# Routing of a mixture of experts: fronts two chunks ahead, experts chosen on logits, wide one-hot comparisons, four weight buffers

### Which function is being tuned?

```python
x = x + 0.5 * ffn(layernorm(x))
x = x + memory_scan(layernorm(x))        # untouched by the change
x = x + 0.5 * ffn(layernorm(x))

def ffn(flat):                           # E = 8 experts, TOP_K = 2, D = 256, hidden 512
    router_probs = softmax(flat @ router_w + router_b)
    topk_probs, topk_idx = top_k(router_probs, 2)
    weights = zeros_like(router_probs).at[arange(T)[:, None], topk_idx].add(topk_probs)
    shared_out = gelu(flat @ sw1 + sb1) @ sw2 + sb2
    expert_out = gelu(flat @ rw1[e] + rb1[e]) @ rw2[e] + rb2[e]      # for each e
    return shared_out + sum_over_e(expert_out * weights)
```

### What does the change do?

Fronts run two chunks ahead of the tiles that use them, with four sets of small buffers. GpSimd computes the scale and shift of a front, and in the first feed-forward the low halves of fronts 1 to 7. The choice of experts works on shifted logits instead of probabilities; one exponential per feed-forward, for both halves, gives the weights. The row one-hots of the first half stay on GpSimd, those of the second half become two wide VectorE comparisons, and the half-tile one-hots become wide comparisons over 16 columns of tokens at once. The weights go through four buffers instead of two, with the attention weights last, during the routed tiles. The order of the engines' programs around the shared tiles is rewritten.

```diff
-        row_of = [half(w).rearrange("p (i b) -> p i b", b=128) for w in (dyn[:, 12288:14336], dyn[:, 8192:10240])]
+
+        def row_of(n, b):
+            at = 12288 if b == 0 else 6144 if n == 0 else 8192
+            return half(dyn[:, at:at + 2048]).rearrange("p (i b) -> p i b", b=128)
...
-        stage = [b2[:, 0:1024], b2[:, 1024:2048]]
+        lg = dyn[:, 17408:18432]
...
+        def stage(k, i):
+            if k == NU:
+                return dyn[:, 10240 + i * 1024:11264 + i * 1024]
+            return b2[:, i * 1024:(i + 1) * 1024] if ring(k) == 0 else dyn[:, 8192 + i * 1024:9216 + i * 1024]
...
-                        sp.wait_ge(w_lo.sem, w_lo.at(k - 1, i + 1))
+                    if k == NU:
+                        sp.wait_ge(tok_ps.sem, tok_ps.at(0))
+                    elif k > 1:
+                        sp.wait_ge(w_lo.sem, w_lo.at(k - 2, i + 1))
+                    done = stage_ld[ring(k)][i]
...
+                    if n == 0 and i == 1:
+                        sp.wait_ge(w_lo.sem, w_lo.at(NU - 1))
                         sp.dma_start(b2[:, :], consts_in[:, C_B2:C_BLK]).then_inc(c_b2.sem, 16)
...
+                    if n == 0 and i == 4:
+                        load_weights(NU)
                         sp.dma_start(csc[:, :], consts_in[:, C_BLK:C_END]).then_inc(c_sc.sem, 16)
...
             load_x(0)
             load_weights(0)
-            for M in range(1, NM):
+            load_x(1)
+            load_weights(1)
+            for M in range(2, NM):
                 load_x(M)
...
             for M in range(NM):
                 front_out(0, M)
                 if M == 0:
-                    load_weights(1)
-                elif M == 3:
                     load_weights(2)
-                elif M >= 5:
-                    load_weights(M - 2)
-            for k in range(6, NU + 1):
+                elif M == 6:
+                    load_weights(3)
+            for k in range(4, NU):
                 load_weights(k)
             routed(0)
...
-            def front_rstd(f):
+            def front_scale(f):
+                i = f % 4
                 pool.wait_ge(ln_mv.sem, ln_mv.at(f))
-                pool.tensor_tensor(f_ve[f % 2], mv[:, f % 2, :, 1], ln_eps, ALU.add).then_inc(ln_ve.sem, 1)
-                pool.wait_ge(ln_ve.sem, ln_ve.at(f))
-                pool.tensor_tensor(f_rs[f % 2], f_ve[f % 2], neg_half, ALU.pow).then_inc(ln_rs.sem, 1)
-
-            def row_one_hots(n, b):
-                pool.wait_ge(rt.sem, rt.at(2 * n + b))
-                if n == 0 and b == 0:
-                    pool.wait_ge(c_in.sem, c_in.at(0))
+                if f >= 4:
+                    pool.wait_ge(ln_xn.sem, ln_xn.at(f - 4))
+                pool.tensor_scalar(f_ve[i], mv[:, i, :, 1], LN_EPS, SX ** -2, ALU.add, ALU.mult).then_inc(ln_sc.sem, 1)
+                pool.wait_ge(ln_sc.sem, ln_sc.at(f, 1))
+                pool.tensor_tensor(f_rs[i], f_ve[i], neg_half, ALU.pow).then_inc(ln_sc.sem, 1)
+                pool.wait_ge(ln_sc.sem, ln_sc.at(f, 2))
+                pool.tensor_tensor(f_mr[i], mv[:, i, :, 0], f_rs[i], ALU.mult).then_inc(ln_sc.sem, 1)
+                pool.wait_ge(ln_sc.sem, ln_sc.at(f, 3))
+                pool.tensor_tensor(f_nb[i], none, f_mr[i], ALU.subtract).then_inc(ln_sc.sem, 1)
+
+            def front_low(f):
+                pool.wait_ge(xh_ok.sem, xh_ok.at(f))
+                pool.tensor_tensor(xhl(f)[:, :, 1, :], xnf(f), xhl(f)[:, :, 0, :], ALU.subtract)\
+                    .then_inc(xl_pool.sem, 1)
+
+            def row_one_hots(n):
+                pool.wait_ge(rt.sem, rt.at(2 * n))
+                tok = cst[:, C_TOK:C_TOK + NCOL]
                 for k in range(2):
                     for i in range(BT):
-                        last = pool.tensor_scalar(row_of[b][:, k * BT + i, :], io, brow[:, k, b * BT + i:b * BT + i + 1],
-                                                  None, ALU.is_equal)
+                        last = pool.tensor_scalar(row_of(n, 0)[:, k * BT + i, :], io, brow[:, k, i:i + 1],
+                                                  tok[:, i:i + 1], ALU.is_equal, ALU.mult)
                 last.then_inc(b_ok.sem, 1)
...
-            for M in range(NM):
-                front_rstd(M)
-            for b in range(2):
-                row_one_hots(0, b)
+            for f in range(4):
+                front_scale(f)
+            pool.wait_ge(c_in.sem, c_in.at(0))
+            for f in range(1, NM):
+                front_low(f)
+                if f + 3 < NM:
+                    front_scale(f + 3)
+            row_one_hots(0)
...
             def tokens(n):
+                pe.wait_ge(b_ok.sem, b_ok.at(n))
                 for b in range(2):
-                    pe.wait_ge(b_ok.sem, b_ok.at(n, b + 1))
                     for i in range(2 * BT):
-                        if i % BT == 0:
-                            pe.wait_ge(a_ok.sem, a_ok.at(n, 2 * b + i // BT + 1))
-                        last = pe.matmul(ps_tok, row_of[b][:, i, :], half_of[b][:, i, :],
+                        if b == 0 and i == 0:
+                            pe.wait_ge(a_ok.sem, a_ok.at(n, 2))
+                        elif b == 1 and i % BT == 0:
+                            pe.wait_ge(a_ok.sem, a_ok.at(n, 5 + i // BT))
+                        last = pe.matmul(ps_tok, row_of(n, b)[:, i, :], half_of[b][:, i, :],
                                          start=b == 0 and i == 0, stop=b == 1 and i == 2 * BT - 1)
                 last.then_inc(tok_ps.sem, 1)
...
-            for M in range(NM):
-                router(0, M)
-                if M == NB + 1:
+            router(0, 0)
+            for u in range(2 * BEFORE[0]):
+                next_tile(u)
+                if 1 <= u <= 3:
+                    router(0, u)
+                elif u == 5:
+                    router(0, 4)
                     positions(0)
-                if M < BEFORE[0]:
-                    for h in range(2):
-                        next_tile(shared_at(0, M, h))
-            positions(1)
+                elif u == 6:
+                    router(0, 5)
+                elif u == 7:
+                    router(0, 6)
+                    router(0, 7)
+                elif u == 9:
+                    positions(1)
             tokens(0)
...
             router(1, NM - 2)
+            positions(2)
             pe.wait_ge(pq_ok.sem, pq_ok.at(NM - 1))
-            for M in range(BEFORE[1]):
-                for h in range(2):
-                    next_tile(shared_at(1, M, h))
-                if M == 0:
+            for u in range(2 * BEFORE[1]):
+                next_tile(PER + u)
+                if u == 1:
                     router(1, NM - 1)
-                    positions(2)
-                elif M == 1:
+                elif u == 2:
                     positions(3)
-                elif M == 2:
-                    tokens(1)
+            tokens(1)
             for i in range(NTILE):
...
-            def router_exp(q):
-                act.wait_ge(rt.sem, rt.at(q, 4))
-                act.activation(lg[:, 1, :, :], lg[:, 0, :, :], ACT.Exp).then_inc(ex_ok.sem, 1)
+            def router_exp(n):
+                act.wait_ge(rt.sem, rt.at(2 * n + 1, 9))
+                act.activation(lg[:, 384:672], lg[:, 0:288], ACT.Exp).then_inc(ex_ok.sem, 1)
...
-            for M in range(NM):
-                front_high(0, M)
-                if M == 0:
-                    split_weights(0)
-                if 1 <= M <= BEFORE[0]:
-                    hidden(shared_at(0, M - 1, 0))
-                    hidden(shared_at(0, M - 1, 1))
-                if M == 3:
-                    split_weights(1)
-                elif M == NB:
+            front_high(0, 0)
+            split_weights(0)
+            front_high(0, 1)
+            split_weights(1)
+            for u in range(2 * BEFORE[0]):
+                hidden(u)
+                if u + 2 < NM:
+                    front_high(0, u + 2)
+                else:
+                    split_weights(u - 4)
+                if u == 10:
                     router_exp(0)
-                elif M >= 5:
-                    split_weights(M - 3)
-            router_exp(1)
-            for k in range(5, NU + 1):
-                split_weights(k)
+            split_weights(8)
             for i in range(NTILE):
                 hidden(routed_at(i))
+                if i == 5:
+                    split_weights(NU)
...
-            for M in range(BEFORE[1]):
-                for h in range(2):
-                    hidden(shared_at(1, M, h))
-                if M == 0:
-                    router_exp(3)
+            for u in range(2 * BEFORE[1]):
+                hidden(PER + u)
+                if u == 3:
+                    router_exp(1)
...
             def choose(n, b, part):
                 q = 2 * n + b
-                step = steps_of(rt, q, (0, 4, 12)[part])
+                step = steps_of(rt, q, (0, 7)[part])
                 at = slice(b * BT, (b + 1) * BT)
```

(234 more changed lines are left out.)

53 lines of the change are left out of this document (20 added, 33 removed).

### What did one profiled run look like?

One profiled execution on the slowest core, in us unless ns is written; L12 is line 12 of the kernel. 1 busy time (PEld: TensorE's weight loads), 2 busy tenths in 40 slices (PEclk: granted clock), 3 DMA queues, 4 the chain that ended last, 5 costly groups with the idle time before them and its releaser, 6 DMA issues.

```text
span 1355.7 us, 23846 instructions
## 1 busy us (share of the span) xinstructions
PE 1134.1 (84%) x7836; PEld 857.2 (63%) x7836; DVE 755.9 (56%) x1786; ACT 675.5 (50%) x1477; POOL 447.3 (33%) x556
## 2 busy tenths in 40 slices
PE   3971199999976999999999999898776999999860
PEld 2860188888864565555655554475665888888750
DVE  4567734343445668878878756245477434343453
ACT  5763155555533656646656645355352555555420
POOL 1007733433132313313313100012168433331476
PEclk9985599999987999999999999899797999999885
DMA  7334399878621111101101100445272565774344
GB/s 261 94 103 147 114 208 222 221 213 209 123 94 43 47 32 46 48 27 51 48 16 48 32 16 16 125 94 124 63 280 43 138 158 147 157 147 112 94 144 151
DMA packets 202852, 151.00 MB, mean 111 GB/s; under 512 B 156145, under 2 KB 184434, under 8 KB 201970
## 3 DMA queue, kind: packets, MB, share of 16 engines
q1 hardware_dynamic: 188818, 111.83, 30.6%
q0 software_dynamic: 13632, 37.24, 10.9%
q10 hardware_dynamic: 288, 0.42, 0.1%
HBM read 65.57 MB, written 46.66 MB: 83 GB/s over the span
## 4 chain that ended last, share of the span: by engine, by line
PE 70%; DVE 9%; POOL 8%; DMA 5%; ACT 5%; issue 3%; SPq 0%; POOLq 0%; DVEq 0%; ACTq 0%
PE ps L654 18%; PE ps L746 6%; PE ps L747 6%; PE ps L748 6%; PE ps L727 6%; PE ps L728 6%; PE ps L729 6%; PE ps L866 4%; PE ps L899 4%; PE ps L925 4%; POOL dyn L571 3%; POOL dyn L544 3%; DMA dyn<-dyn 3%; PE ps L933 1%; ACT dyn L1006 1%
## 5 line engine op out<-in xcount | busy, mean ns | idle before, releaser
L1289 DVE SCALAR_TENSOR_TENSOR dyn<-dyn 128x512 f16<-128x512 f32 (+1 forms) x236 | 170.7, 728 | 298.0 <-ACT dyn L1006 298.0
L1045 ACT ACTIVATE dyn<-ps,cst 128x256 f32<-128x256 f32 x440 | 182.4, 465 | 263.4 <-PE ps L729 228.0
L746 PE MATMUL ps<-ov_hi,dyn 128*128 (+1 forms) x880 | 243.5, 277 | 30.2 <-DVE dyn L1289 30.1
L727 PE MATMUL ps<-dyn,ov_hi 128*128 128x256 f16 x880 | 244.4, 278 | 18.6 <-DMA dyn<-dyn 18.5
L728 PE MATMUL ps<-dyn,ov_hi 128*128 128x256 f16 x880 | 244.4, 278 | 0.0
L729 PE MATMUL ps<-dyn,ov_lo 128*128 128x256 f16 x880 | 244.2, 277 | 0.0
L747 PE MATMUL ps<-ov_hi,dyn 128*128 (+1 forms) x880 | 243.6, 277 | 0.0
L748 PE MATMUL ps<-ov_lo,dyn 128*128 (+1 forms) x880 | 243.4, 277 | 0.0
L559 POOL DMA_INDIRECT dyn<-xd,token x156 | 153.7, 985 | 235.4 <-DMA dyn<-dyn 198.3
L571 POOL DMA_INDIRECT dyn<-yg,gidx x128 | 128.6, 1005 | 116.5 <-DMA yg<-dyn 75.6
L1006 ACT ACTIVATE dyn<-dyn 128x512 f16<-128x512 f32 (+1 forms) x236 | 155.4, 659 | 17.0 <-DVE dyn L1568 2.6
(11 more groups left out here) (207 smaller groups left out, 1778.2 us busy)
## 6 DMA issues: line engine op xcount, KB each, us to landing
yg<-dyn SPq DMA_DIRECT2D x78, 256.0 KB
b<-w_experts SPq DMA_DIRECT2D x18, 512.0 KB, 4.7
spill_hi<-ov_hi SPq DMA_DIRECT2D x9, 512.0 KB, 3.9
spill_lo<-ov_lo SPq DMA_DIRECT2D x9, 512.0 KB, 4.7
x<-x_in SPq DMA_DIRECT2D x8, 512.0 KB, 8.9
xd<-dyn SPq DMA_DIRECT2D x8, 512.0 KB, 3.6
qd<-b SPq DMA_DIRECT2D x8, 512.0 KB, 2.6
xd<-ov_lo SPq DMA_DIRECT2D x8, 512.0 KB, 4.2
```

Of the source, the lines that this page charges most:

```text
L727: pe.matmul(dst, we_hi[:, w], moving(0, c), start=c == 0, stop=False)
L746: pe.matmul(dst, hh(u)[:, k, tok], we_hi[:, w], start=k == 0, stop=False)
L1045: act.activation(gel[:, k, :], P[(u % 2) * 2 + g][:, (k % 2) * TR:(k % 2 + 1) * TR], ACT.Gelu, scale=1.0 / (SX * SW), bias=cst[:, bass.ds( ...
L1289: return dve.scalar_tensor_tensor(dst, src, scale, hi, ALU.mult, ALU.subtract)
```

### How fast was the old version?

| | before |
|---|---|
| median of 3 runs | 1359.05 us (1358.21 to 1359.27) |
| profiled execution | 1358.32 us, span 1355.7 us |
| PE busy | 1134.1 us (84%) |
| VectorE (DVE) | 755.9 us (56%) |
| ScalarE (ACT) | 675.5 us (50%) |
| GpSimd (POOL) | 447.3 us (33%) |

### Faster or slower?

Faster: a run takes 1.8% less time than it did.

The changed kernel takes 1334.18 us (median of 4 runs, 1331.63 to 1338.24) against 1359.14 us before (1358.21 to 1359.27): a ratio of 0.9817, 95% interval 0.9803 to 0.9832, or 24.9 us less. The profiled execution is the longest of the four, 1338.24 us with a span of 1336.4 us, so its span lies only 19.3 us under that of before (1355.7); what the three faster executions did otherwise, no profile shows.

The account below looks back on a forecast made before the run. The prediction took TensorE's wait before the routed tiles, for token tables that VectorE and GpSimd build step after step, as the bound. It summed 1359 - 29 (first feed-forward) - 4 (second) = 1326 us, 8 times in 10 between 1305 and 1343.

Parts of the forecast that it names:

- The first feed-forward: 29 us forecast: Before the first feed-forward's routed tiles: they start near 143 instead of about 171.5 us, about 29 us gained.
- the price of ScalarE's waits for weights: Last two shared tiles, first feed-forward: ScalarE's splits wait for loads some 6 us at each, so tiles end at 112.
- the 100 that the forecast had added up for VectorE without waits: First feed-forward's shared tiles: VectorE's tiles 25 us, splits 12, choices and places 16, fronts 18, gaps; end near 100 us.
- 34 less some overlap: Behind first feed-forward's shared tiles: splits, comparisons, places, weights, wide passes, token matmuls, gathers, transposition; 112 + 34, near 143 us.
- They run as before, so the gain should last.: First feed-forward's routed tiles: 48 matmuls per tile, 186 in 20 us, still bound by TensorE, so the gain lasts.
- The narrow comparisons: First feed-forward's wait before the change: 64 small half-tile comparisons, 0.37 us each, 24 us with issue.
- The wide ones: Behind first feed-forward's shared tiles: six wide half-tile passes on VectorE, 8.7 us.
- Half as many row comparisons: GpSimd in the second feed-forward: half as many comparisons need about 21 us and start earlier.
- GpSimd's low halves of the fronts: Seven fronts of 128 x 1024, unpriced: with a fuller ScalarE they might stretch shared tiles by some 35 us.
- The second feed-forward: 4 us forecast: Second feed-forward: GpSimd's comparisons shrink but gathers stand uncovered; routed tiles start near 1046 instead of 1050 us, 4 us gained.
- The bad case: Shared tiles stretched some 35 us eat the first gain, uncovered gathers cost 10 us in the second: 1370 us; slower 0.04.

### Why was the prediction right in its direction and range, and too high in its gain?

**The measured cause.** The 24.9 us come mostly from the first feed-forward. There choices (now on logits), weight splits and fronts were put between the shared tiles, and the weights went through four buffers, the attention weights later. In the profiles VectorE's way from the last shared tile to the table of tokens fell from 50.9 to 24.5 us, and the way from the table to the first routed tile from 18.1 to 9.8 us; 16.4 us were lost again because the shared tiles end later. With all of this and the old one-hot comparisons kept, the kernel took 1343.99 us, a ratio of 0.9869 to the kernel before, 17.8 us of gain, and the first routed tile started at 155.5 instead of 171.5 us. The four buffers with the later attention weights, put alone into the kernel before, gave a ratio of 0.9966, 4.7 us. The order, the choice on logits and the fronts were not run apart from the buffers, so their share is what is left. The new one-hots alone gave 0.9987, 2 us, and about 7 us on top of the rest (0.9869 to 0.9817).

**The direction and the time.** 1326 us was forecast, 1334.18 measured, inside the range of 1305 to 1343; "faster" was right. The gain was forecast as 33 us and is 24.9. The profiled execution, the slowest of four, shows 19.3 us, and the terms below are read from it.

**The first feed-forward: 29 us forecast, 18.3 us in the profile.** The step that failed is the price of ScalarE's waits for weights. The forecast saw that the loads follow VectorE's weight splits and that ScalarE's splits, placed between its tiles, wait for the loads. It set some 6 us for each of the last two shared tiles, so that these would end at 112 us. The trace has 8.4 and 9.7 us, 18.0 instead of 12, and VectorE's last low half of a shared tile ends at 118.9 us. That the waits were the term is shown: with VectorE's splits one place earlier in its program, and the same work, ScalarE waited 3.7 us for weights before the last shared tile, which ended at 101.9 us, near the 100 that the forecast had added up for VectorE without waits; the first routed tile started at 135.4 us and the kernel took 1319.39 us.

The other 3 us are behind the shared tiles. From 112 to 143 us the forecast left 31 us there, 34 less some overlap; it took 34.3 (118.9 to 153.2). That the 34 itself came out is partly luck. Three splits stand ahead of the table and not two (6.8 us instead of 5), and gathers and transposition took 9.8 us with the copy of the table, not 8; on the other side the token matmuls, put at 2 us, ran beside the last of these splits.

**"They run as before, so the gain should last."** This was said of the routed tiles, and it failed too, by less. From the first matmul to the start of the last result the 39 routed tiles took 212.0 us before and 217.2 us after in the profiled runs. Before, TensorE never waits inside them. After, it waits 0.9 and 2.0 us, each time for a transposition, and right behind the second wait its granted clock falls: the mean from 223 to 233 us is 0.86, part of it at 1.2 and the rest at 2.4 GHz, and TensorE runs 81 matmuls in these 10 us instead of some 93. In the kernel before the clock stays at 1.00 from 181 us to the end of these tiles. The two waits and the lower clock make up most of the 5.2 us. Moving the attention weights, constants and spills away from the first routed tiles did not cure it (219 us). One thing goes with it in every profile: where the first routed tile starts 15.5 to 18 us behind the token table, so that the next tiles are gathered by then, the routed tiles take 212 us; where it starts 8.8 to 9.8 us behind, 213.6 to 219 us. No run tested that by itself, so why the transpositions come late stays open.

**The narrow comparisons.** VectorE's 64 small half-tile comparisons were put at 24 us before the change, 64 times the mean of one; the chain of waits has 9.3 + 9.1 = 18.4. The price was no term of the sum. The wide ones were priced well (8.7 forecast, 8.3 measured), so replacing narrow by wide saved 10 us and not 15 on VectorE, and the row comparisons that VectorE took over cost 4.4 of them. In the new order the narrow ones take only 15.1 us, so there the table gained 2.7 us from the new one-hots (143.42 against 146.15).

**GpSimd.** Half as many row comparisons were forecast at 21 us, at the price of the old ones. They took 31.8 us in the first feed-forward and 33.9 in the second. The new form, which multiplies by the token as well, takes 0.79 us with VectorE idle where the old took 0.60, and single ones take up to 5.5 us beside VectorE's wide passes. It did no harm in the changed kernel, where they start early enough. In the kernel before it is one of two reasons why the one-hots alone brought almost nothing: there 32 comparisons took 42.9 us, where 64 had taken 42.2. The other is that the first transposition still stood behind SyncE's weight loads, until 167.3 us. GpSimd's low halves of the fronts, which the forecast feared, took 2.1 to 2.6 us each and stretched no tile by tens of us.

**The second feed-forward: 4 us forecast, 5.3 us measured** from the memory's last output to the first routed result, and 8.1 us to the first routed matmul, of which the forecast spoke; the term was put too small. The mechanism was as said: GpSimd's comparisons left the chain of waits, VectorE's own work ended the table, and with the token matmuls behind all shared tiles the gathers and transposition, 8.3 us, were no longer covered. With the old one-hots in the new order this stretch gained nothing (88.6 us against 86.9), and with the new one-hots in the old order 1.2 us (85.7), so here the gain needed both.

**The bad case.** The forecast gave 1370 us for the case that GpSimd's low halves and a fuller ScalarE made the shared tiles some 35 us longer. They did end 16.4 us later than before, but with 18 us of waiting for weights in them and not for busy engines.

### What carries over to other kernels?

Where an engine's in-order program mixes the work of one chain (tiles) with that of another (weights), price the whole loop that gives a buffer back (here VectorE's split frees it, SyncE loads it, ScalarE splits the new weights) and place each release ahead of long work: moving VectorE's splits one tile earlier was worth 15 us, where the whole change had brought 24.9. When several things fill a hole, a change that removes only one of them shows little alone (the one-hots 2 us, the buffers 4.7); look for what ends the wait next before it is priced. A count that halves is no time that halves: price the new form of the instruction from a row of its own, and look at what the other engine runs beside it.

### What did the runs show of the hardware that was not expected?

GpSimd's comparison of 128 x 128 has a steady price and a few very long exceptions. The lines give the shortest, middle and longest duration in ns, first in the kernel before, then in the changed kernel, then in the kernel before with the new one-hots alone:

```profile
L544 POOL TENSOR_SCALAR dyn<-cst,brow x128: 594/598/2582, 108.5 to 1035.7; 128x128 f16<-128x128 f32 x128
```

```profile
L578 POOL TENSOR_SCALAR dyn<-cst,brow x64: 781/787/5462, 72.1 to 1005.9; 128x128 f16<-128x128 f32 x64
```

```profile
L545 POOL TENSOR_SCALAR dyn<-cst,brow x64: 787/796/5041, 109.7 to 1032.9; 128x128 f16<-128x128 f32 x64
```

With VectorE idle one comparison took 594 to 597 ns with one operation in the kernel before, and 785 to 788 ns in the changed kernel with a second operation and factor. The means of a feed-forward, 662 and 681 ns of the old form and 1006 to 1356 ns of the new, are pulled up by the exceptions. Beside two of VectorE's wide comparisons of 2.3 us each, which read two tensors, one of GpSimd's took 5.04 us. Beside VectorE's narrow comparisons, which read one tensor and one value per partition, 60 of the old form took 595 to 649 ns. So with the one-hots alone it was VectorE's new wide work that held up GpSimd's comparisons, beyond the second operation of 0.19 us. The Trainium skill ("GPSIMD Engine Reference", section Architecture) says that GpSimd shares its port to SBUF with VectorE; these long ones fit that, and no run here shows that the port is the cause.
